# Attention and feed-forward kernel: five groups' product loads on GpSimd's queue, weights loaded behind the projections

### Which function is being tuned?

```python
q = split_heads(layernorm(x) @ Wq + bq)       # 16 heads of 8
k = split_heads(ctx @ Wk + bk); v = split_heads(ctx @ Wv + bv)
_, idx = top_k(norm(q), 64)                   # 64 of 128 positions of each head
scores = q[idx] @ k[idx].T / sqrt(8)
full = zeros.at[idx].set(softmax(scores) @ v[idx])
x = x + full @ Wo + bo
h = bit_linear(layernorm(x), w1)              # activations to 8 bits, weights to -1, 0, 1
h = silu(depthwise_conv1d(h, conv_w, conv_b)) # 3 taps, 512 channels
out = x + bit_linear(h, w2)
```

### What was edited?

`load_products` becomes a helper that any engine's queue can issue. SyncE issues it for groups 0 to 2, GpSimd for groups 3 to 7, behind its work of the projection stage. The loads of w1, w2, Wo and then of the convolution's weights, its bias and bo move behind SyncE's `move_max(sp, 1)`; with them move the sums of the weights' magnitudes on VectorE, TensorE's `weight_sums`, and `weight_scales`. x is loaded one group at a time, two groups ahead.

```diff
--- before.py
+++ after.py
@@ -43,6 +43,7 @@
     PROD = 16 * 6
     CHUNKS = 4
     UNUSED = 96 + 320
+    BYSP = 3
     FIRST = {5: (0, 4), 6: (4, 10), 7: (10, 16)}
 
     ctx_g = ctx_in.rearrange("(g b) t d -> g t b d", b=G)
@@ -199,9 +200,9 @@
             for g in range(NG - 2, NG):
                 eng.wait_ge(part_st[g], 16)
 
-        def load_x(eng, g, n):
-            eng.dma_start(x_all[:, g * GT:(g + n) * GT].rearrange("p (b d) -> p b d", d=D),
-                          x.rearrange("b t d -> t b d")[:, g * G:(g + n) * G]).then_inc(x_in[g], 16)
+        def load_x(eng, g):
+            eng.dma_start(x_all[:, g * GT:(g + 1) * GT].rearrange("p (b d) -> p b d", d=D),
+                          x.rearrange("b t d -> t b d")[:, g * G:(g + 1) * G]).then_inc(x_in[g], 16)
 
         def wait_moved(eng, p):
             eng.wait_ge(nm_in[p % 2], 64 * (p // 2 + 1))
@@ -215,20 +216,32 @@
                     r, of = 64 * h + row, H * part + HP * h
                     eng.dma_start(qop[g][r:r + 1, :, c:c + 2 * T], nmT[p % 2][of:of + HP, :]).then_inc(nm_in[p % 2], 16)
 
+        def load_products(eng, g):
+
+            eng.wait_ge(part_st[g], 16)
+            eng.wait_ge(S["clear_ok"], 2 * CHUNKS * (g + 1))
+            op = op_most[:, g, :, :, :] if g < NG - 1 else op_last[:, :, :, :]
+            for s, kpart, qpart in ((0, 2, 0), (4, 1, 0), (1, 0, 0), (5, 0, 1), (2, 0, 2), (6, 1, 1)):
+                of = scr[g, 0, kpart]
+                part = H * HP * GT
+                eng.dma_start(op[s:128:ROWS].rearrange("p f k t -> p f (k t)"),
+                             bass.AP(of.tensor, of.offset, [[HP * GT, H], [(PARTS + qpart - kpart) * part, 2], [1, HP * GT]]))\
+                    .then_inc(prod_in[g], 16)
+
         @block.sync
         def _(sp):
             def load_ctx(g):
                 sp.dma_start(ctx_sb[g % 2][:, :].rearrange("p (b d) -> p b d", b=G), ctx_g[g]).then_inc(ctx_s[g % 2], 16)
 
-            load_x(sp, 0, 1)
+            load_x(sp, 0)
             load_ctx(0)
             for dst, src in ((wq_sb, Wq), (wk_sb, Wk), (wv_sb, Wv)):
                 sp.dma_start(dst[:, :], src).then_inc(S["wqk_in"], 16)
-            load_x(sp, 1, 1)
+            load_x(sp, 1)
             load_ctx(1)
             sp.dma_start(bv_r[:, :, :], bv.partition_broadcast(128).unsqueeze(1).broadcast_to([128, G, D]))\
                 .then_inc(S["bv_in"], 16)
-            load_x(sp, 2, 2)
+            load_x(sp, 2)
 
             def load_weights():
                 sp.dma_start(w1_n[:, :, :], w1.rearrange("(c p) d -> p c d", p=128)).then_inc(S["w2_in"], 16)
@@ -246,18 +259,6 @@
                 sp.wait_ge(S["klo_ok"], g + 1)
                 sp.dma_start(scr[g].rearrange("f a h n -> (f a) (h n)").rearrange("r (p t) -> p r t", t=GT),
                              qkp[g][:, :, :, :].rearrange("p f a t -> p (f a) t")).then_inc(part_st[g], 16)
-
-            def load_products(g):
-
-                sp.wait_ge(part_st[g], 16)
-                sp.wait_ge(S["clear_ok"], 2 * CHUNKS * (g + 1))
-                op = op_most[:, g, :, :, :] if g < NG - 1 else op_last[:, :, :, :]
-                for s, kpart, qpart in ((0, 2, 0), (4, 1, 0), (1, 0, 0), (5, 0, 1), (2, 0, 2), (6, 1, 1)):
-                    of = scr[g, 0, kpart]
-                    part = H * HP * GT
-                    sp.dma_start(op[s:128:ROWS].rearrange("p f k t -> p f (k t)"),
-                                 bass.AP(of.tensor, of.offset, [[HP * GT, H], [(PARTS + qpart - kpart) * part, 2], [1, HP * GT]]))\
-                        .then_inc(prod_in[g], 16)
 
             def ones_rows(g0, n):
 
@@ -276,26 +277,21 @@
                 if g + 2 < NG:
                     sp.wait_ge(S["cT_ps"], g + 1)
                     load_ctx(g + 2)
-                if g in (1, 2):
-                    load_x(sp, 2 * g + 2, 2)
-                if g == 3:
-                    load_weights()
-                if g == 4:
-                    load_small_weights()
-
-                if g > 1:
-                    load_products(g - 2)
+                if 0 < g < NG - 2:
+                    load_x(sp, g + 2)
+
+                if 1 < g < 2 + BYSP:
+                    load_products(sp, g - 2)
                 if g == 3:
                     ones_rows(0, 2)
                 if g == NG - 1:
                     move_max(sp, 0)
             store_parts(NG - 1)
             move_max(sp, 1)
-
-            load_products(NG - 2)
+            load_weights()
             ones_rows(2, 5)
             ones_rows(NG - 1, 1)
-            load_products(NG - 1)
+            load_small_weights()
             for p in range(2, NP):
                 move_max(sp, p)
 
@@ -362,13 +358,18 @@
                 if g % 2 == 0 and g >= 4:
                     mask_rows((g - 4) // 2)
 
-            pool.wait_ge(S["bo_in"], 32)
             pool.wait_ge(S["xn_ok"], NG)
             mask_rows(NSETS - 2)
-            for g in range(3):
-                xbo(g)
+            load_products(pool, BYSP)
+            pool.wait_ge(S["bo_in"], 32)
+            xbo(0)
+            xbo(1)
+            load_products(pool, BYSP + 1)
             mask_rows(NSETS - 1)
-            for g in range(3, NG):
+            for g in range(BYSP + 2, NG):
+                load_products(pool, g)
+                xbo(g - BYSP)
+            for g in range(NG - BYSP, NG):
                 xbo(g)
             projections_over(pool)
             pool.wait_ge(S["t_done"], UNITS)
@@ -618,7 +619,7 @@
                                   ALU.add).then_inc(S["v_sb"], 1)
 
             def moments(g):
-                dve.wait_ge(x_in[g if g < 2 else g // 2 * 2], 16)
+                dve.wait_ge(x_in[g], 16)
                 if g > 0:
                     dve.wait_ge(S["xn_ok"], g)
                 stats_of(g, S["stat_step"], S["var_ok"], g)
@@ -692,10 +693,6 @@
                     for i in range(3, ROUNDS):
                         select_round(m, i)
                     select_end(m)
-                if g == 5:
-                    dve.wait_ge(S["w2_in"], 32)
-                    chain(dve.tensor_reduce(wabs[:, 0:1], w1_n[:, :, :], AX.XY, ALU.add, apply_absolute_value=True))
-                    chain(dve.tensor_reduce(wabs[:, 1:2], w2_n[:, :], AX.X, ALU.add, apply_absolute_value=True))
             select_begin(NSETS - 1)
             split(1)
             values(NG - 1)
@@ -870,11 +867,16 @@
                 chain(dve.reciprocal(wsc[:, :], wabs[:, :]))
                 chain(dve.reciprocal(winv[:, :], wsc[:, :]))
 
-            beside = {2: lambda: query_masks(0, NSETS - 1), 12: lambda: weight_scales(), 15: lambda: select_end(m)}
+            def weight_magnitudes():
+                dve.wait_ge(S["w2_in"], 32)
+                chain(dve.tensor_reduce(wabs[:, 0:1], w1_n[:, :, :], AX.XY, ALU.add, apply_absolute_value=True))
+                chain(dve.tensor_reduce(wabs[:, 1:2], w2_n[:, :], AX.X, ALU.add, apply_absolute_value=True))
+
+            beside = {2: lambda: query_masks(0, NSETS - 1), 13: lambda: weight_magnitudes(), 15: lambda: select_end(m)}
             for i in range(ROUNDS):
                 beside[4 + i] = lambda i=i: select_round(m, i)
             attend(1, 0, beside)
-            attend(2, 1)
+            attend(2, 1, {3: lambda: weight_scales()})
             attend(3, 2, {3: lambda: query_masks(NSETS - 1, NSETS)})
             for s in range(4, NG):
                 attend(s, s - 1)
@@ -1021,7 +1023,7 @@
             turn_max(1)
 
             def weight_sums():
-                pe.wait_ge(S["mask_ok"], 1)
+                pe.wait_ge(S["x1_ok"], 1)
                 pe.wait_ge(S["w_step"], 2)
                 pe.matmul(psW, ones[:, :], wabs[:, :], start=True, stop=True).then_inc(S["wabs_ps"], 1)
 
@@ -1070,6 +1072,8 @@
                 if p in (0, 3):
 
                     pe.wait_ge(S["mask_ok"], 1 if p == 0 else 2)
+                if p == 1:
+
                     pe.wait_ge(S["w_step"], 3)
                 flat = ctxn[:, :, :].rearrange("p h d -> p (h d)")
                 for w in range(2):
@@ -1131,7 +1135,7 @@
                         turn_max(p)
                     if t == 0 and n == 1:
                         query_masks(0, NSETS - 1)
-                    if t == 0 and n == 5:
+                    if t == 1 and n == 2:
                         weight_sums()
                     if t == 2 and n == 3:
                         query_masks(NSETS - 1, NSETS)
```

### What does the profiler show before the change?

One profiled execution on the slowest core, in us unless ns is written; L12 is line 12 of the kernel. 1 busy time (PEld: TensorE's weight loads), 2 busy tenths in 40 slices (PEclk: granted clock), 3 DMA queues, 4 the chain that ended last, 5 costly groups with the idle time before them and its releaser, 6 DMA issues.

```text
span 334.3 us, 8321 instructions
## 1 busy us (share of the span) xinstructions
PE 285.3 (85%) x2997; PEld 169.1 (51%) x3002; DVE 250.1 (75%) x807; ACT 218.0 (65%) x407; POOL 83.5 (25%) x132
## 2 busy tenths in 40 slices
PE   0999769388675899999999999679999999999953
PEld 0656436155443556665666666434555555555422
DVE  7358759566896788989999987647978988973651
ACT  1688744245363677878887878565867868768652
POOL 7566856402602998000000000110100100100000
PEclk9999995858595799999999999979999999999985
DMA  5679999999495000000000000000010110110111
GB/s 161 113 190 288 298 259 222 292 310 332 128 248 133 6 7 4 4 6 5 7 6 4 4 4 5 3 0 2 0 32 0 31 33 0 31 33 0 33 31 31
DMA packets 25675, 27.57 MB, mean 82 GB/s; under 512 B 2966, under 2 KB 23830, under 8 KB 24086
## 3 DMA queue, kind: packets, MB, share of 16 engines
q1 hardware_dynamic: 24838, 26.95, 30.2%
q0 software_dynamic: 512, 0.13, 0.2%
q10 hardware_dynamic: 288, 0.00, 0.0%
HBM read 18.16 MB, written 8.39 MB: 79 GB/s over the span
## 4 chain that ended last, share of the span: by engine, by line
PE 56%; DVE 14%; SPq 9%; DMA 9%; issue 4%; POOL 3%; ACT 3%; another core or an unknown queue 1%; ACTq 0%; DVEq 0%
PE bank L1173 25%; PE bank L950 7%; PE bank L1055 7%; PE bank L914 5%; DVE negmax L644 4%; SPq L258 4%; DMA x_all<-in_x_dram 3%; DMA scr<-qkp 3%; DMA op_most<-nmT 3%; PE bank L1193 2%; PE bank L1082 2%; PE bank L1183 2%; SPq L216 2%; DVE ctxn L720 2%; POOL op_most L331 2%
## 5 line engine op out<-in xcount | busy, mean ns | idle before, releaser
L644 DVE TENSOR_REDUCE negmax<-bank 128x4 f32<-128x512 f32 x128 | 83.6, 684 | 24.1 <-PE bank L950 23.9
L463 ACT ACTIVATE probs<-bank 128x512 f32<-128x512 f32 x128 | 74.1, 597 | 28.5 <-PE bank L1042 28.3
L1173 PE MATMUL bank<-w1t,xqT 128*128 128x512 f32 x192 | 88.2, 599 | 0.7 <-ACT xqT L505 0.7
L349 POOL TENSOR_TENSOR rstd<-vare,minus_half 128x4 f32<-128x4 f32 x16 | 16.8, 1048 | 154.6 <-DVE vare L587 154.4
L1173 PEld LDWEIGHTS bank<-w1t,xqT 128*128 128x128 f32 x192 | 34.3, 191 | 33.6 <-issue 32.5
L950 PE MATMUL bank<-op_most 64*128 64x128 bf16 x448 | 44.4, 231 | 8.1 <-DVE negmax L644 3.8
L1055 PE MATMUL bank<-probs,v_all 128*18 128x128 f32 x1024 | 44.6, 285 | 2.3 <-ACT probs L463 1.1
L1042 PE MATMUL bank<-op_most 64*128 64x128 bf16 x448 | 43.9, 226 | 2.1 <-DMA op_most<-nmT 2.1
L950 PEld LDWEIGHTS bank<-op_most 64*128 64x128 bf16 x448 | 26.2, 99 | 28.2 <-DVE negmax L644 14.1
L525 ACT ACTIVATE z<-z,zsc 128x512 f32<-128x512 f32 x32 | 21.1, 710 | 16.4 <-DVE zsc L803 16.4
L331 POOL MEMSET op_most<- 128x512 f32 x56 | 26.5, 525 | 12.3 <-DMA scr<-op_most 6.1
(11 more groups left out here) (127 smaller groups left out, 449.6 us busy)
## 6 DMA issues: line engine op xcount, KB each, us to landing
op_most<-scr SPq DMA_DIRECT2D x42, 256.0 KB, 7.3
scr<-qkp SPq DMA_DIRECT2D x6, 768.0 KB, 5.8
ctx_sb<-in_ctx_dram SPq DMA_DIRECT2D x8, 256.0 KB, 6.0
out_dram<-osb SPq DMA_DIRECT2D x8, 256.0 KB, 2.3
x_all<-in_x_dram SPq DMA_DIRECT2D x3, 512.0 KB, 6.7
scr<-op_most SPq DMA_DIRECT2D x2, 768.0 KB, 8.8
op_last<-scr SPq DMA_DIRECT2D x6, 256.0 KB, 6.8
op_most<-nmT SPq DMA_DIRECT2D x56, 4.0 KB
```

Source lines behind the costliest of these rows:

```text
L463: act.activation(probs[N % PRING][:, :], tbank[n % TRING][:, :], ACT.Exp, scale=SCALE).then_inc(S["exp_ok"], 1)
L644: dve.tensor_reduce(negmax[N // 8 % 2][:, b % 2, h0:h0 + 7:2], sbank[N % SRING][:, :].rearrange("p (h k) -> p h k", h=4), AX.X, ALU.max, n ...
L1173: last = pe.matmul(ybank[b][:, :], xqT[u][:, b, tap:tap + T], w1t[:, tap, :], start=False, stop=(tap == TAPS - 1), skip_group_check=True)
```

### How fast was the old version?

| quantity | value |
|---|---|
| median of 3 runs | 339.81 us |
| profiled execution: its own time, span | 336.09 us, 334.3 us |
| TensorE busy | 285.3 us (85%) |
| VectorE busy | 250.1 us (75%) |
| ScalarE busy | 218.0 us (65%) |
| GpSimd busy | 83.5 us (25%) |
| DMA queue of SyncE (q1) | 26.95 MB |
| DMA queue of GpSimd (q0) | 0.13 MB |

### What did the forecast say?

It took full DMA and SyncE's in-order queue to bound the projection stage, then TensorE's wait for bo_in to hold the first attention pass. Terms -9.5 + 13 - 5 + 1 = -0.5 us gave 339 us, range 331 to 348.

### Did it help?

| | before | after |
|---|---|---|
| median | 339.15 us (4 runs, 336.55 to 339.97) | 363.78 us (4 runs, 362.87 to 364.86) |
| profiled execution: its time, span | 336.09 us, 334.3 us | 362.87 us, 360.9 us |
| TensorE busy | 285.3 us | 289.2 us |
| VectorE busy | 250.1 us | 251.3 us |
| q1 (SyncE), q0 (GpSimd) | 26.95 MB, 0.13 MB | 19.08 MB, 8.00 MB |

The account below looks back on a forecast made before the run.

Parts of the forecast that it names:

- The projection stage ends 9.5 us sooner: Projection stage: three product loads (4.7 MB) and six weight issues taken out end it 9 to 10 us earlier, -9.5 us.
- The wait for bo costs 13 us: Before the first attention pass: TensorE idles for bo_r, about 8.5 us of issues plus landing, +13 us.
- rival of 348 us: After projections: late weights issue at loaded prices, land in 7.9 us beside GpSimd's group 3; wait about 23 us; slower 0.36.
- TensorE's wait of about 5 us before the second pass goes (-5): Second attention pass: third move of maxima, no longer behind product loads on SyncE's queue, lands sooner, -5 us.
- the loads beside later moves of maxima cost +1: Attention: loads of groups 5 to 7 against later moves, plus VectorE's two weight reductions in the first pass, +1 us.
- The attention's other passes and the feed-forward keep their pace: Attention passes other than those priced, and the feed-forward stage: pace unchanged, no term in the sum.
- the forecast -0.5: Whole kernel: sum of the four terms, -9.5 + 13 - 5 + 1 = -0.5 us, nearly nothing.

Follow-up runs that it names:

- the short loads: Kernel after with TensorE's bo_in wait moved to first use and GpSimd's product loads of groups 4 to 7 cut to one eighth: 340.84 us, ratio 1.0136.

### Why was the prediction wrong?

Forecast were 339 us and a range of 331 to 348; it is 363.78 us against 339.15 before, ratio 1.0821. The main cause of the loss is one wait: TensorE waits for the bias bo and for Wo before its first attention pass, and the change put these loads behind the projections. It stood 16.4 us. With that wait alone moved to the first matmul that reads Wo, all loads left where the change has them, the kernel took 347.71 us (ratio 1.0354, from 1.0821): nearly three fifths of the loss. That is shown, not argued. This wait stood in the forecast, at 13 us. What failed are the two gains that were to pay for it: 9.5 us from a shorter projection stage, and 5 us from a wait ahead of the second attention pass.

- **The projection stage ends 9.5 us sooner (failed: 0 us).** The prediction counted bytes and issues taken out, and did not price the third part of the change, x one group at a time. In the trace after, DMA is down to 85 GB/s in 60 to 70 us (293 before), but the stage ends at 86.3 us as before: within it VectorE waits three times for x, 5.6, 3.3 and 4.2 us, where it waited once. The kernel before had issued all of x by 27.1 us. Now x of the last three groups is issued at 33.1, 41.1 and 52.0 us, each behind a store of parts and six product loads, and it landed up to 9.10 us after its issue in the chain, on a full DMA. With x in pairs again, and nothing else undone, the stage ended at 81.1 us and the kernel took 357.52 us, 6.3 us less. The full 9.5 us were not there either: ScalarE and GpSimd then wait 5.3 and 4.7 us for stores (8.7 and 6.1 us in the trace before).
- **The wait for bo costs 13 us (mechanism right, size 16.4).** The issues took 6.4 us, not 8.5: 0.40 to 0.54 us each for the weights, with little ahead of them in SyncE's queue. The landing took 9.54 us, where the sum had about 4.5, since GpSimd's 1.5 MB of group 3 had been issued from 87.8 us on. With all products on SyncE's queue bo_r landed in 5.75 us and TensorE waited 13.2 us. DMA: Bandwidth & Descriptors of the Trainium skill ("Issuing engines are not separate DMA queues") says that DMAs that ScalarE, SyncE or GpSimd start run on the same 16 DMA engines and interleave; the trace agrees, 9.54 against 5.75 us. The prediction named this clash in its rival of 348 us, a wait of about 23 us, but counted the stage's gain against it.
- **TensorE's wait of about 5 us before the second pass goes (-5), and the loads beside later moves of maxima cost +1, with VectorE's sums of the weights' magnitudes (failed: +7.4 in place of -4).** This is the largest miss, 11.4 us. All waits of TensorE for moves of maxima in the trace before add up to 2.1 us; the 6.32 us of the chain were a landing, of which most was hidden. There was nothing like 5 us to win. And the later moves became the second cost. Each pair of sequences needs its maxima in the operand tiles, by four DMAs of 4 KB; those landed 6.79 and 7.58 us after their last issue (2.88 us in the trace before, where the DMA share was 0.02 from 123 us on), and TensorE, short of work, ran at a granted clock of 0.79 in 123 to 150 us where it had 1.00. With the product loads of the last four groups cut to an eighth of their bytes (same issues, their scores left out) on top of the later wait, the kernel went from 347.71 to 340.84 us (ratio 1.0354 to 1.0136) and these waits vanished, although TensorE then waited 3.6 us behind a VectorE that was held up beside GpSimd's bias sums. DMA: Bandwidth & Descriptors of the Trainium skill ("Queues, rings and completion order") says that each DMA engine takes turns between the queues it has work for, a packet at a time. The late landings are in keeping with such sharing; that the turns alone make them 4 to 5 us later is not shown.
- **"The attention's other passes and the feed-forward keep their pace" (2.9 us off).** From 160 to 200 us the passes did, with TensorE busy 9.5 to 9.7 us of each 10 at full clock in both traces. The first six convolution matmuls took 5.49 us instead of 2.84; the feed-forward stage had 115.5 us against 112.6. The granted clock was 0.50 over them (245 to 251 us), the lower of its two levels, 1.2 GHz; it was 0.95 before (221 to 225 us). With the wait at first use the stage had 112.7 us, in the other variants 114.6 to 115.6. Why the clock came up later in most variants was not tried; in the 7 us ahead TensorE was busy 4.00 us after and 4.14 us before.

In the profiled spans the stage's 0, the wait's 16.4, the rest of the attention's 7.4 and the feed-forward's 2.9 make 26.7 us, measured 26.6. The misses, 9.5 + 3.4 + 11.4 + 2.9 = 27.2 us, are the way there from the forecast -0.5.

With the three costs out (wait at first use, an eighth of the bytes, x in pairs) the kernel took 332.98 us, ratio 0.9885 (0.9763 to 1.0007). Its projection stage was 7.4 us shorter than in the kernel before, so most of the forecast gain can be had, but the attention was 2.0 us and the feed-forward stage 2.1 us longer. What a kernel gains that loads all its bytes was not tried. The three do not add cleanly: x in pairs brought 6.3 us alone and 7.9 us at the end.

### What carries over to other kernels?

When loads move to a later point, list every wait on their semaphores first: a wait placed early "because it is long done" (here for Wo and bo; Wo is first read 17.5 us into the attention) turns into a stop. Moved to its use it cost TensorE nothing here, by 1.3 us: bo had landed at 101.9 us and Wo was read at 103.2 us. Freed bandwidth is worth only what the next wait allows, so price each part of a change, and look at which input then comes last. A landing time in the chain is not a wait: look up what the engine itself stood for before counting on getting it back. Bulk loads on another engine's queue are not out of the way of small transfers that gate a loop: look for stretches where such transfers and the bulk meet.

### What did the runs show of the hardware?

One tiny VectorE instruction was held for 5.8 us. With all products on SyncE's queue, GpSimd did six bias sums in one go, and VectorE's product of two SBUF tiles of 128x32, 0.18 us as a rule, waited for the last of them. The two engines and TensorE, each from its own timeline (start us, us):

```profile
122.75 5.77 DVE L710 TENSOR_TENSOR rmask<-rden,mask_all 128x32 f32<-128x32 f32 x1
```

```profile
121.10 7.37 POOL L343 TENSOR_TENSOR x_all<-x_all,bo_r 128x512 f32<-128x512 f32 x6
```

```profile
129.50 0.69 PE L1079 MATMUL bank<-ident,ctxn 128*128 128x128 f32 x2 [5.93 <-DVE ctxn L716]
```

TensorE lost 5.93 us by it. A VectorE sum of a PSUM and an SBUF tile was not held: in the kernel before it took its usual 0.42 us amid five such GpSimd sums.

```profile
109.48 0.42 DVE L728 TENSOR_TENSOR x_all<-bank,x_all 128x256 f32<-128x256 f32 x1
```

```profile
108.49 6.17 POOL L345 TENSOR_TENSOR x_all<-x_all,bo_r 128x512 f32<-128x512 f32 x5
```

SBUF — State Buffer of the Trainium skill ("Who interferes with whom") says that a VectorE instruction with two SBUF inputs contends with a GpSimd instruction that reads SBUF, over ports that are an exclusive lock. The trace agrees, and here the hold lasted over several GpSimd instructions in a row, 5.77 us against 1.28 us for one. It need not last to the end of the row. With the short loads four GpSimd sums ran from 121.39 to 126.32 us; one VectorE instruction with two SBUF inputs was held 3.50 us and came through at 125.17 us, the next took 1.18 us. The other kernels have rows of four or five sums too, and their longest product of this kind took 0.88 us (before), 1.19 us (after) and 1.99 us (the wait at first use). No run was made to take this apart.

The price of an issue went with what SyncE's own queue held, and not with how busy the DMA engines were: the same loads of w1, w2, Wo, the convolution's bias and bo took SyncE 0.43 to 0.54 us each in the kernel after, where only four small moves stood ahead of them, and 0.90 to 2.44 us in the kernel before, behind bulk loads of its own. The DMA share was about the same, 1.01 (89 to 94 us) after and 0.98 (33 to 38 us) before. GpSimd's issues of a product load took 0.50 us each, SyncE's 0.59 us.
